# Attention masks moved to ScalarE, softmax denominators inverted earlier, norms transposed tile by tile

## The diff under test

The parts of it are:

- Values are masked by ScalarE, in three copies with a column of the mask as scale, and so is the h=1 half of the keys of pair 2 (first attention) and of pairs 1 and 2 (second), in six copies each.
- The denominators of pairs 0 and 1 are summed where they were. Those of pairs 2 and 3 go into the banks of the scores. They are summed ahead of the weighing, and inverted ahead of it.
- `layer_norm` transposes a tile's two halves when that tile is ready. The norm ahead of the scan has 9 warm-up products instead of 12.
- The banks of the merge are dealt in another order. GpSimd's two additions there wait for the transposed norm instead of for the merged rows.
- 3 warm-up products stand ahead of the projection.

```diff
-            warm_up(pe, ps_t[0], ident, 12)
-            pe.wait_ge(normed, TILES)
-            for h in range(parts):
-                if h == THIRDS - 1:
-                    pe.wait_ge(wrapped, TILES)
+            warm_up(pe, ps_t[0], ident, fillers)
+
+            def turn(h, t):
+                at = h * (TH if thirds else DH)
+                last = pe.transpose(ps_t[h][:, t * TP:(t + 1) * TP], x[:, t, at:at + wide], ident[0:TP, 0:TP])
+                if t == TILES - 1:
+                    last.then_inc(turned, 1)
+
+            for t in range(TILES):
+                pe.wait_ge(normed, t + 1)
+                for h in range(2):
+                    turn(h, t)
+            if thirds:
                 for t in range(TILES):
-                    at = h * (TH if thirds else DH)
-                    last = pe.transpose(ps_t[h][:, t * TP:(t + 1) * TP], x[:, t, at:at + wide], ident[0:TP, 0:TP])
-                last.then_inc(turned, 1)
+                    pe.wait_ge(wrapped, t + 1)
+                    turn(THIRDS - 1, t)
...
+    def mask_keys_by_head(self, act, k, p):
+
+        tokens = k[0:DH, 1, p * PAIR:(p + 1) * PAIR].rearrange("c (i t) -> c i t", i=2)
+        for j in range(HH):
+            last = act.activation(self.kb[p][:, 1, :, j, :], tokens, ACT.Copy, scale=self.masks["k"][:, j:j + 1])
+        last.then_inc(self.kb_act, 1)
+
+    def wait_keys(self, pe, p):
+
+        pe.wait_ge(self.kb_done[0], p + 1)
+        if p in self.by_act:
+            pe.wait_ge(self.kb_act, self.by_act.index(p) + 1)
+        else:
+            pe.wait_ge(self.kb_done[1], self.by_dve.index(p) + 1)
...
-        ps_s = [banks.ps(f"ps_s{u}", [PROWS, BANK]) for u in range(2)]
+        free_s = [banks.ps(f"ps_s{u}", [CROWS, BANK]) for u in range(2)]
+        ps_s = [bank[0:PROWS] for bank in free_s]
         ps_p = [banks.ps(f"ps_p{u}", [K3, BANK]) for u in range(2)]
         ps_c0 = banks.ps("ps_c0", [CROWS, BANK])
         ps_v = [banks.ps(f"ps_v{u}", [K3, BANK]) for u in range(2)]
         ps_c = [ps_c0, banks.ps("ps_c1", [CROWS, BANK])]
+        ps_den = [bank[:, 2 * PAIR:4 * PAIR] for bank in ps_c + free_s]
...
-            def weigh(p):
+            def denominators(p):
                 u = p % 2
                 pe.wait_ge(p_copied, p + 1)
                 if p >= 2:
-                    pe.wait_ge(c_done, p - 1)
+                    pe.wait_ge(sub_done, p + 1)
                 by_half = probT[u][:].rearrange("c (a b i) t -> c b a (i t)", a=2, b=2)
                 for b in range(2):
                     at, n = b * ROW_B, CROWS_OF[b]
-                    pe.matmul(ps_c[u][at:at + n, CCOLS:2 * CCOLS], vmask[:, 0:n], by_half[:, b], start=True, stop=True)
+                    last = pe.matmul(ps_den[p][at:at + n], vmask[:, 0:n], by_half[:, b], start=True, stop=True)
+                if p >= 2:
+                    last.then_inc(den_mm, 1)
+
+            def weigh(p):
+                u = p % 2
                 pe.wait_ge(vb_done, p + 1)
+                if p >= 2:
+                    pe.wait_ge(c_done, p - 1)
...
             scores(3)
+            denominators(0)
             weigh(0)
             turn(2)
+            denominators(1)
             weigh(1)
             values(2)
+            denominators(2)
             turn(3)
             values(3)
+            denominators(3)
             weigh(2)
             weigh(3)
...
-            for p in range(PAIRS):
-                exps(p)
-                copy_p(p)
+            def mask_values(p):
+                u = p % 2
+                act.wait_ge(v_mm, p + 1)
+                if p == 0:
+                    act.wait_ge(ops.prepared, 2)
+                if p >= 2:
+                    act.wait_ge(pv_mm, p - 1)
+                for r in range(H3):
+                    cols = slice(r * HD, (r + 1) * HD)
+                    last = act.activation(vb[u][:, :, :, cols], ps_v[u][:, 0:2 * D].rearrange("c (i g f) -> c i g f", i=2, g=GS)[:, :, :, cols],
+                                          ACT.Copy, scale=vmask[:, r * HD:r * HD + 1])
+                last.then_inc(vb_done, 1)
+
+            act.wait_ge(*ops.masks.ready)
+            wait_all(act, after["k"][1])
+            for p in ops.by_act:
+                ops.mask_keys_by_head(act, k, p)
+            mask_values(0)
+            exps(0)
+            copy_p(0)
+            exps(1)
+            mask_values(1)
+            copy_p(1)
+            exps(2)
+            copy_p(2)
+            exps(3)
+            mask_values(2)
+            copy_p(3)
+            mask_values(3)
...
-            def mask_values(p):
+            def invert(p):
                 u = p % 2
-                dve.wait_ge(v_mm, p + 1)
-                if p == 0:
-                    dve.wait_ge(ops.prepared, 2)
                 if p >= 2:
-                    dve.wait_ge(pv_mm, p - 1)
-                dve.tensor_tensor(vb[u][:, :, :, 0:W3], ps_v[u][:, 0:2 * D].rearrange("c (i g f) -> c i g f", i=2, g=GS),
-                                  vmask[:].rearrange("c (g f) -> c g f", g=GS).unsqueeze(1).to_broadcast([K3, 2, GS, W3]),
-                                  ALU.mult).then_inc(vb_done, 1)
+                    dve.wait_ge(den_mm, p - 1)
+                    dve.wait_ge(c_done, p - 1)
+                else:
+                    dve.wait_ge(pv_mm, p + 1)
+                dve.reciprocal(rden[u][:], ps_den[p].rearrange("c (a t) -> c a t", a=2)).then_inc(rden_done, 1)
 
             def normalise(p):
                 u = p % 2
                 dve.wait_ge(pv_mm, p + 1)
-                dve.reciprocal(rden[u][:], ps_c[u][:, CCOLS:2 * CCOLS].rearrange("c (a t) -> c a t", a=2)).then_inc(rden_done, 1)
                 dve.wait_ge(rden_done, p + 1)
                 if p == 0:
                     dve.wait_ge(ops.prepared, 3)
@@ -1514,27 +1576,27 @@
 
             dve.wait_ge(*ops.masks.ready)
             wait_all(dve, after["k"][1])
-            for p in range(ops.masked[1], 2):
-                ops.mask_keys(dve, k, 1, p)
+            for p in ops.by_dve[ops.masked[1]:]:
+                if p < PAIRS - 1:
+                    ops.mask_keys(dve, k, 1, p)
             totals, ranked, pooled = extras(dve) if extras else (None, None, None)
-            mask_values(0)
             if extras:
                 totals()
-            ops.mask_keys(dve, k, 1, 2)
             center(0)
             center(1)
             ops.mask_keys(dve, k, 1, 3)
-            mask_values(1)
             center(2)
             if extras:
                 ranked()
             center(3)
             if extras:
                 pooled()
+            invert(0)
             normalise(0)
+            invert(1)
             normalise(1)
-            mask_values(2)
-            mask_values(3)
+            invert(2)
+            invert(3)
             normalise(2)
             normalise(3)
...
-    ops = Operands(nc, ctx, "fat", weights["msk"], DH + 1)
+    ops = Operands(nc, ctx, "fat", weights["msk"], DH + 1, (2,))
...
-        ps_mix = [banks.ps(f"ps_mix{t}", [TP, BANK]) for t in range(TILES)]
-        ps_m = banks.ps("ps_m", [TP, BANK])
-        ps_ctx = [banks.ps(f"ps_ctx{t}", [TP, BANK]) for t in range(TILES)]
+        c0, c1, m0, m1, c2, m2, ps_m = (banks.ps(f"ps_{n}", [TP, BANK]) for n in "ctx0 ctx1 mix0 mix1 ctx2 mix2 mask".split())
+        ps_ctx, ps_mix = [c0, c1, c2], [m0, m1, m2]
...
-            pool.wait_ge(merged, TILES)
+            wait_all(pool, n2_done)
             pool.tensor_tensor(R[:], R[:], h[:], ALU.add).then_inc(base, 1)
...
-    ops = Operands(nc, ctx, "aat", weights["msk"], DH)
+    ops = Operands(nc, ctx, "aat", weights["msk"], DH, (1, 2))
...
+            pe.wait_ge(*W.ready)
+            warm_up(pe, ps[TILES - 1], ident, 3)
             wait_all(pe, att_done)
```

More of the change, by code:

```diff
@@ L723, in tokenizer, with layer_norm @@
         m.give_back()
-def layer_norm(nc, owner, tag, ident, src, featT, after, x1=None, add_to=None, gb=None, twice=False, thirds=False):
+def layer_norm(nc, owner, tag, ident, src, featT, after, x1=None, add_to=None, gb=None, twice=False, thirds=False, fillers=12):
     with ExitStack() as ctx:
@@ L841, in mamba @@
         x1 = m.sb("x1", [TP, TILES, D])
-        feat_done, base_done = layer_norm(nc, m, "mln", ident, R, featT, [], x1=x1, add_to=R, gb=weights["mln"], twice=True)
+        feat_done, base_done = layer_norm(nc, m, "mln", ident, R, featT, [], x1=x1, add_to=R, gb=weights["mln"], twice=True,
+                                          fillers=9)
         W_in, W, W_out = weights["inp"], weights["scn"], weights["outp"]
@@ L1310, with __init__ @@
 class Operands:
-    def __init__(self, nc, ctx, tag, masks, rows):
+    def __init__(self, nc, ctx, tag, masks, rows, by_act):
         m = Mem(nc, ctx, tag)
-        self.rows, self.masks = rows, masks
+        self.rows, self.masks, self.by_act = rows, masks, by_act
+        self.by_dve = [p for p in range(PAIRS) if p not in by_act]
         self.kb = [m.sb(f"kb{p}", [DH, 2, 2, HH, POS]) for p in range(PAIRS)]
```

(15 more changed lines are left out.)

## What the kernel has to compute

```python
h = tokens(x)                               # stem convolution, deformable convolution: 36 tokens of 192 per image
h = h + mamba(_layernorm(h))                # selective scan, forward and backward
h = h + routed_ffn(_layernorm(h))           # below
h = h + rotary_attention(_layernorm(h))     # 12 heads of 16, as below but with rotated q and k
h = h + experts(_layernorm(h))              # gated experts and a shared one

# routed_ffn
normed = _ln(hidden_states, g1, b1)
scores = sigmoid(einsum('bld,d->bl', normed, Wr) + br)
q, kk, v = (heads(normed @ W + b) for W, b in ((Wq, bq), (Wk, bk), (Wv, bv)))
probs = softmax(einsum('bhld,bhmd->bhlm', q, kk) / sqrt(dh))
attn_out = einsum('bhlm,bmhd->blhd', probs, v).reshape(b, l, d) @ Wo + bo
mix_out = (normed + scores[..., None] * pooled[:, None, :]) @ Wm + bm
h = hidden_states + where(attn_mask[..., None], attn_out, mix_out)   # mask: the tokens of least score
return h + gelu(_ln(h, g2, b2) @ W1 + bf1) @ W2 + bf2
```

## Where the time went without the edit

| what | us |
|---|---|
| median of 3 runs (lowest, highest) | 340.59 (338.22, 341.88) |
| profiled execution, its own time | 337.37 |
| its span, slowest core (all cores) | 336.1 (330.0 to 336.1) |
| TensorE products, busy | 284.8 (85%) |
| VectorE, busy | 242.8 (72%) |
| ScalarE, busy | 156.9 (47%) |
| GpSimd, busy | 133.3 (40%) |
| three normalising operations (L766) ahead of the first attention, in the chain of waits | 0.88 |

### One profiled run, no edit

One profiled execution on the slowest core, in us unless ns is written; L12 is line 12 of the kernel. 1 busy time (PEld: TensorE's weight loads), 2 busy tenths in 40 slices (PEclk: granted clock), 3 DMA queues, 4 the chain that ended last, 5 costly groups with the idle time before them and its releaser, 6 DMA issues. The chain is left out here.

```text
span 336.1 us, 4378 instructions; the slowest of 8 cores (330.0 to 336.1 us)
## 1 busy us (share of the span) xinstructions
PE 284.8 (85%) x1541; PEld 198.9 (59%) x1541; DVE 242.8 (72%) x393; ACT 156.9 (47%) x307; POOL 133.3 (40%) x91
## 2 busy tenths in 40 slices
PE   8896999999789887897666659699979899698797
PEld 7453668687666652453222225577859667586466
DVE  0867999991343698979999996589830588538873
ACT  2858995800056495473455451545033225055230
POOL 0000347640020799996999960263220071001100
PEclk9979799999997699578999999999979999799999
DMA  7944961000002899958699100000000000000000
GB/s 145 189 116 106 241 158 36 26 26 8 0 0 34 138 150 200 237 94 211 199 201 272 45 0 0 2 0 3 2 1 0 0 0 4 0 2 1 0 2 26
DMA packets 19151, 24.16 MB, mean 72 GB/s; under 512 B 4580, under 2 KB 17105, under 8 KB 19034
## 3 DMA queue, kind: packets, MB, share of 16 engines
q1 hardware_dynamic: 19130, 23.89, 31.6%
HBM read 23.55 MB, written 0.33 MB: 71 GB/s over the span
## 5 line engine op out<-in xcount | busy, mean ns | idle before, releaser
L1185 POOL TENSOR_TENSOR mb_bu<-mb_du,mb_b_row 128x864 f32<-128x864 f32 x31 | 62.2, 2033 | 3.9 <-DVE mb_hs L1234 2.4
L1002 PE MATMUL mb_ps_y<-mb_prod,ident 128*128 128x512 f32 (+1 forms) x88 | 39.7, 576 | 22.5 <-DVE mb_prod L1242 22.5
L431 PE MATMUL tok_ring<-tok_wts,tok_stem_pt 120*96 120x288 f32 (+1 forms) x160 | 43.7, 428 | 3.9 <-DVE tok_wts L679 3.7
L1002 PEld LDWEIGHTS mb_ps_y<-mb_prod,ident 128*128 128x128 f32 x88 | 16.0, 198 | 44.7 <-DVE mb_prod L1242 32.5
L1234 DVE TENSOR_TENSOR_SCAN mb_hs<-mb_hs,mb_bu 128x864 f32<-128x864 f32 x21 | 40.9, 1949 | 1.3 <-ACT mb_hs L1115 1.3
L598 POOL TENSOR_TENSOR tok_wts<-tok_wts,tok_coords_b 96x576 f32<-96x576 f32 x7 | 22.0, 3141 | 49.3 <-DVE tok_wts L673 49.3
L431 PEld LDWEIGHTS tok_ring<-tok_wts,tok_stem_pt 120*96 120x96 f32 (+1 forms) x160 | 26.4, 171 | 18.3 <-issue 5.2
L1115 ACT ACTIVATE mb_hs<-mb_free,mb_a_neg 128x288 f32<-128x288 f32 x48 | 20.2, 474 | 21.6 <-DVE mb_prod L1242 18.6
L1115 ACT ACTIVATE mb_hs<-mb_delta,mb_a_neg 128x288 f32<-128x288 f32 x45 | 20.2, 493 | 11.5 <-DVE mb_prod L1242 9.7
L547 ACT ACTIVATE tok_wts<-tok_coords_b,tok_pix_xy 120x576 f32<-120x576 f32 x35 | 24.9, 781 | 0.0
L1242 DVE TENSOR_TENSOR mb_prod<-mb_hs,mb_c_row 128x864 f32<-128x864 f32 x22 | 23.3, 1058 | 1.6 <-DVE mb_hs L1234 0.9
(11 more groups left out here) (344 smaller groups left out, 552.2 us busy)
## 6 DMA issues: line engine op xcount, KB each, us to landing
mb_b_row<-bc_scratch SPq DMA_DIRECT2D x32, 144.0 KB, 8.1
mb_c_row<-bc_scratch SPq DMA_DIRECT2D x32, 144.0 KB, 7.3
tok_coords_b<-offset_scratch SPq DMA_DIRECT2D x7, 540.0 KB, 10.0
w_exp_w<-in_e_w SPq DMA_DIRECT2D x6, 384.0 KB
tok_w_dcn<-in_dcn_w SPq DMA_DIRECT2D x1, 1152.0 KB, 10.7
w_mlp_w<-in_ffn_w SPq DMA_DIRECT2D x2, 576.0 KB
tok_patches<-in_patches SPq DMA_DIRECT2D x6, 168.0 KB, 4.5
w_inp_w<-in_in_w SPq DMA_DIRECT2D x1, 576.0 KB
```

The source lines that it names most:

```text
L431: return pe.matmul(ps_smp[n % 2][h][:, 0:HALF_SMP], stem_pt[0:rows, n, k, :], wts[n % HAT_RING][0:rows, k, h * HALF_SMP:(h + 1) * HALF_SMP ...
L1002: last = pe.matmul(ps_y[:, at_cols], ident[:], flat(x)[:, at_cols], start=n == 0, stop=n == UNITS - 1)
L1185: pool.tensor_tensor(bu[n % RING][:], du[d][:], b_row[n % ROW_RING][:].unsqueeze(1).to_broadcast([P, DT, TOK]), ALU.mult).then_inc(bu_done, 1)
```

## On the chip

Faster: a run takes 2.6% less time than it did.

The changed kernel takes 328.75 us (median of 4 runs, 327.6 to 329.27), against 341.0 us (338.22 to 341.88) for the kernel before. The ratio of the two is 0.974, with a 95% interval of 0.970 to 0.978; it leaves out executions in which the cores of one die ran longer at a lower clock, so it is nearer to 1 than the ratio of the medians. The kernel before varies more from run to run than the changed one. The profiled executions took 337.37 and 328.46 us, a difference of 8.9 us, and the rest of this text explains that difference. The kernel before was at its fast end in that execution: its medians are 3 to 4 us higher.

The account below looks back on a forecast made before the run. The prediction took the order of work, not any engine's total busy time, as the bound; 1.5 + 1.5 + 1.8 + 1.2 + 1.4 + 1.3 + 0.3 = 9.0 us, from 340.6 to 331.6 us; predicted 331.8 us, range 327.5 to 336.5.

Parts of the forecast that it names:

- Projection at full clock: Projection after second attention: gap closed and warm-up products in it, its 12 products run at full clock, 1.8 us back.
- Norm ahead of the MLP: Norm before MLP: GpSimd's additions wait, normalising operations save 1.2 us; low clock in first products mostly vanishes, 1.4 us.
- Second attention: Start: ScalarE masks, softmax of pair 0 and TensorE's end about 1.5 us earlier; end: early inversions, about 1.5 us more.
- The end: Second attention after the last weighing: with both inversions done ahead, about 1.5 us goes.
- First attention: VectorE gains as in the second, but mixer products and the mask fill TensorE behind the weighing: 1.3 us.
- Other norms: Norms other than the one ahead of the MLP: transposing by tile gives only 0.3 us.
- ScalarE as the rival: ScalarE's 42 small operations, 10.4 us, delay every pair: about 344 us; chance 0.04 for slower by over 1%.

Follow-up runs that it names:

- the attentions' part of the change alone: Kernel before plus masks on ScalarE, early denominators and inversions, merge's banks dealt anew, 3 warm-up products ahead of the projection; norms and GpSimd's additions unchanged: 334.88 us, ratio 0.982.

## Afterwards

### Why the prediction was right, and where its steps missed

The forecast was 331.8 us, within 327.5 to 336.5, and the kernel takes 328.75 us. The main cause of the gain is that TensorE no longer stands idle where later work depends on it. That saves the idle time itself, and it keeps TensorE's granted clock from falling to 0.5, its level of 1.2 GHz. Of the 8.9 us between the slowest cores of the profiled executions, 4.2 us are waits that are gone (2.0 ahead of the projection, 1.5 ahead of the MLP, 0.7 in the first attention) and 3.3 us are clock (1.7 in the MLP, 1.6 from the projection to the experts' products). The largest single piece is the stretch from the second attention's rotary products to the experts' products: 30.6 to 35.1 us over the cores before, 28.7 us on every core after. With the attentions' part of the change alone it was 28.5 us on every core, and the kernel took 334.9 us. With GpSimd's additions alone moved the kernel took 334.7 us.

**Projection at full clock: forecast 1.8 us, measured 1.75 us on the profiled core; right there, but one core's loss was taken for all.** The 12 products fell from 3.87 to 2.12 us. Other cores had lost more: three spent 35.0 to 35.1 us in the stretch where an undisturbed core needs 30.6, since their clock stayed low through the next norm. The loss was 0, 1.7 or about 4.5 us after the same idle time of 2.1 us. With 3 warm-up products as the only edit all 8 cores took 30.6 us, in the one execution that was read, the fastest of its four. In the changed kernel the early inversions and the warm-up products both close the gap. With late inversions and the warm-up products 1.33 us stayed idle and the clock fell on two of 8 cores. Early inversions without warm-up products were not run; VectorE's last result is there 0.3 us before the projection starts, so the warm-up products may themselves hold it up.

**Norm ahead of the MLP: forecast 1.2 us of order and 1.4 us of clock; right, and both a little too small.** VectorE's three normalising operations fell from 2.15 to 0.95 us on the profiled core. Its operation on the variance, which the forecast had left out, fell from 0.54 to 0.17 us. Between the context products and the MLP 1.1 to 1.5 us went, depending on the core. The MLP's first products fell from 7.75 to 6.06 us, 1.7 us of clock; three of 8 cores had lost that before, none after. With the additions' wait as the only edit both effects were there on every core, so it is GpSimd's work at that place that held VectorE up. The Trainium skill, in "SBUF — State Buffer", section "SBUF: two separate sides", calls the port pair that VectorE and GpSimd share an exclusive lock, held for a whole instruction; it names the forms of VectorE operations that take it. The trace agrees in its pattern: beside GpSimd's operations the three took 1.23, 0.36 and 0.71 us, single ones held up and one not at all, where each takes 0.37 us without.

**Second attention: forecast 3.0 us, measured 2.0 us; the step that failed is that an earlier softmax ends TensorE's work as much earlier.** The projection starts 22.2 us behind the first rotary products, where it took 24.2. The first exponentials did come 1.15 us earlier (10.68 us behind the rotary products, not 11.83), but the last weighing ended only 0.5 us earlier (21.53 us, not 22.06), against 1.5 us forecast. Ahead of that weighing TensorE had waited only 0.35 us for masked keys and 0.50 us for exponentials; both waits are gone, and there was no other wait of that kind to save. Part of it went again, because the last values now wait for ScalarE, 0.90 us where VectorE took 0.56. The end gave 1.45 us of the forecast 1.5.

The two halves of this part also do not add, as the forecast had added them. With early inversions but the masks on VectorE the projection started at 24.0 us, nearly no gain; with the masks on ScalarE but late inversions at 23.7 us. Both together give 22.2 us. VectorE does not come to the early inversions while it has the last masks ahead of them in its queue, and taking the masks away leaves one inversion of 1.05 us and the end of another behind the weighing.

**First attention: forecast 1.3 us, measured 0.7 us.** The stretch to the context products went from 22.9 to 22.2 us. The term that was mis-sized is how much VectorE's gain moves TensorE, whose chain runs through the mixer's products there (2.3 us of them, before and after). With masks on VectorE and early inversions it was 22.8 us, and with masks on ScalarE and late inversions 22.2, so the masks carry this gain; the new order of the banks was in both kernels and brings 0.1 us at most.

**Other norms: forecast 0.3 us from transposes by tile; missed in kind.** No stretch shows a gain from them, and the projection with the norm behind it takes 6.51 us with them where the attentions' part alone, with the old norm, takes 6.34. But the norm ahead of the scan got 9 warm-up products instead of 12, and that turned out to be worth 2 to 3 us: put back to 12 alone, the kernel took 331.8 us, and the stretch from that norm to the first attention averaged 120.3 instead of 118.1 us. On all 8 cores a stretch of about 10 us at the low clock was back, which only 3 of the changed kernel's 8 cores are without. The profile before had these low stretches, and the forecast did not ask what fewer warm-up products would do to them.

**ScalarE as the rival: priced at 247 ns an operation, 10.4 us in all; measured 11.7 us of busy time for its 42 operations, 0.28 us each.** They mostly fill its idle time; only the last values of each attention are on the path. The forecast's price for this case does not follow from its terms: without the 9.0 us of gain and with 10.4 us of delay behind it the sum is 331.6 + 10.4 = 342.0 us, not 344.

On the slowest cores the pieces are 1.5 us up to the first attention, 0.7 in it, 1.5 to the MLP, 1.7 in it, 2.0 to the projection and 1.6 from there to the experts' products. That is 9.0 us against 8.9 us between the profiled executions. That the forecast's 9.0 us came out so near is in part luck: what it counted too high in the attentions (1.7 us), the norms (0.3 us) and behind the projection (0.2 us) stood against 1.5 us ahead of the first attention that it did not count and 0.6 us too little around the MLP. Half of those 1.5 us lies ahead of the scan's first products, where the cores of one execution differ by up to 3.6 us, and the slowest core of either kernel had the low clock behind it. The medians differ by more, 12.3 us. In all eight executions of the kernel before that took 341.4 to 342.1 us and whose cores are on record, the slowest core had a mean granted clock of 0.935, against 0.944 in the profiled execution. From one such core of 340.3 us and the profiled 336.1 us that is an estimated 3.3 us more lost to the low clock (0.065 x 340.3 - 0.056 x 336.1, if TensorE is busy in all of it) of the 4.2 us between them. Where in the kernel those cores lost it was not read.

### What to carry to other kernels

Read a clock loss on all cores before pricing it: the slowest core pays the worst draw, so closing a short gap of TensorE, or filling it with a few products, can be worth more than the profiled core shows. Here early inversions on VectorE helped only once no operation with later input stood ahead of them in its queue; ask for each half of a change what the other half leaves in the queue. Ask how long TensorE waits ahead of a stretch before crediting an earlier result to it: here 0.85 us of waits were all that 1.15 us of earlier exponentials could give back. An addition on GpSimd whose result is needed late is better kept from running beside VectorE's operations on the path.

### What the runs showed of the hardware that was not expected

- After the same 2.1 us of idle time TensorE's clock fell on five of 8 cores of one execution and stayed full on three. Where it fell it stayed low for under 4 us on two cores and about 10 us on three. With 0.83 us of products and then 1.3 us idle it fell on none of 8 cores in one execution of one kernel and on two of 8 in an execution of another. The Trainium skill, in "TensorE: Matmul & The Clock Gate", section "What's actually happening", says that the number of slow products at a kernel's start varies from run to run with the phase of the clock gate. The traces agree as far as they go: cores with one program and one idle time differ.
- More warm-up products are not always better. Three products more ahead of the scan brought a stretch of about 10 us at a clock of 0.5 on 8 of 8 cores, some 10 us later, where 9 products left 14 of 24 cores without it. Why the number matters there is open.
- Small copies on ScalarE cost less in a row than their records say. Twelve copies of 72 columns lasted 339 ns each by their records, but together took 3.1 us, as each began 0.25 us behind the one before it; eight copies of 96 columns elsewhere took 2.0 us, at 247 ns each.
- Beside GpSimd's operations three equal operations of VectorE took 1.23, 0.36 and 0.71 us, and 0.37 us each without: a mean over such a group hides which one was held up.
